# Last sequence of a fused Mamba-2, memory-pool and MLP layer: another order of the last step on every engine

### What does this kernel compute?

```python
xn = _layernorm(x)
# _L0_attn_ref(xn)
y = _mamba2(_rmsnorm(xn, norm_w), ...)            # recurrence, gating by silu(z), rmsnorm, out_w
h = jax.nn.relu(y @ scorer_w1.T)
scores = jax.nn.sigmoid((h @ scorer_w2.T)[..., 0])
pool, prio, counts = _update_memory(y, scores, summ_w, ...)   # the best 50 tokens by score, over 0.5
retrieve_mask = (jnp.mean(scores, axis=1) > TAU2) & (counts > 0)
q = y @ q_w.T;  k = pool @ k_w.T;  v = pool @ v_w.T
attn = jax.nn.softmax(jnp.where(memory_mask, einsum('btd,bpd->btp', q, k) * scale, -1e9))
retrieved = einsum('btp,bpd->btd', attn, v)
gate = jax.nn.sigmoid(concatenate([y, retrieved]) @ gate_w.T)
s = xn + y + gate * retrieved * retrieve_mask
# _L0_ffn_ref(xn): weights of +1 and -1, 256 -> 512 -> 512 -> 128
g = _silu(s2 * dense(k2, 2 * relu(s1 * dense(k1, 2 * relu(s0 * dense(k0, [xn, -xn]))))))
return x + s * g
```

### What was edited?

Only the last step changes. On TensorE the decay segments, the last recurrence, its gating and its output projection come first; the two MLP layers of the last sequence come later, with the four quarters of layer 2 and then layer 3 set between the products of the last pools. ScalarE, VectorE and GpSimd follow the same order. The pools, attentions and retrievals of the last sequences get other PSUM banks, with other waits. The retrieval mask rm gets a column for each sequence, and the function choose is split into count_ranks and place, which for sequence b - 2 stand on either side of the last gating.

```diff
@@ -177,7 +177,7 @@
         key = sb("key", [P, T])
         th = sb("th", [P, T])
         msum = sb("msum", [P, NB])
-        rm = sb("rm", [P, 1])
+        rm = sb("rm", [P, NB])
         keyc = sb("keyc", [P, TJ])
@@ -212,7 +212,7 @@
         def pX(r):
-            return pG if r == NB - 1 else bank[5]
+            return {NB - 2: pA, NB - 1: pG}.get(r, bank[5])
         def pS(b, k):
@@ -220,11 +220,11 @@
         def pW(r):
-            return {NB - 4: pA, NB - 3: pA, NB - 2: pB, NB - 1: bank[5]}.get(r, pG)
+            return {NB - 3: pB, NB - 2: bank[5], NB - 1: pA}.get(r, pG)
         def pR(r):
-            return {NB - 4: pY, NB - 2: pY, NB - 1: bank[0]}.get(r, bank[1])
+            return {NB - 4: pY, NB - 3: pB, NB - 2: bank[5], NB - 1: pA}.get(r, bank[1])
@@ -482,7 +482,7 @@
                 if has(b, 1):
                     pe.wait_ge(S["craw_ready"], 2 * b + 4)
                 else:
-                    pe.wait_ge(S["h_ready"], b)
+                    pe.wait_ge(S["yT_ready"], b)
                 for j in range(TJ):
                     o = pO[:, j * D:(j + 1) * D]
@@ -499,8 +499,11 @@
             def scorer_row(b):
                 pe.wait_ge(S["h_ready"], b + 1)
-                if not has(b, 1):
+                if b == NB - 1:
                     pe.wait_ge(S["mix_ready"], 3 * NB)
+                    pe.wait_ge(S["atT_ready"], NB - 3)
+                elif b == NB - 2:
+                    pe.wait_ge(S["decay_ready"], 3 * NB - 1)
                 elif has(b, -1):
                     pe.wait_ge(S["m_ready"], b)
                     pe.wait_ge(S["vv_ready"], b)
@@ -568,13 +571,9 @@
             def logits(r):
-                if r == NB - 4:
-                    pe.wait_ge(S["decay_ready"], 3 * NB - 1)
-                elif r == NB - 3:
-                    pe.wait_ge(S["atT_ready"], r)
-                elif r == NB - 2:
+                if r == NB - 3:
                     pe.wait_ge(S["rt_ready"], NB)
-                elif r == NB - 1:
+                elif r >= NB - 2:
                     pe.wait_ge(S["vv_ready"], r)
                 else:
                     pe.wait_ge(S["mix_ready"], 3 * (r + ATTEND) + 3)
@@ -600,13 +599,9 @@
                 pe.wait_ge(S["atT_ready"], r + 1)
                 if r == NB - 4:
                     pe.wait_ge(S["ysum_ready"], 2 * NB)
-                elif r == NB - 2:
-                    pe.wait_ge(S["fin0_ready"], r - 1)
-                elif r == NB - 1:
-                    pe.wait_ge(S["glin_ready"], TJ * NB)
-                else:
-                    pe.wait_ge(S["h2_hi_ready"], 2 * min(r + BLEND, NB))
-                    pe.wait_ge(S["h2_lo_ready"], 2 * min(r + BLEND, NB))
+                elif r < NB - 4:
+                    pe.wait_ge(S["h2_hi_ready"], 2 * (r + BLEND))
+                    pe.wait_ge(S["h2_lo_ready"], 2 * (r + BLEND))
                 pe.wait_ge(S["vv_ready"], r + 1)
                 for j in range(TJ):
@@ -679,49 +674,49 @@
                 x_by_token(b)
                 out_proj(b - 1)
+                segment(b, 0)
+                segment(b, 1)
+                scores(b)
+                segment(b, 2)
+                key_T(b - 2)
                 layer3(b - 1)
                 sum_squares(b - 1)
-                scores(b)
-                segment(b, 0)
-                segment(b, 1)
-                retrieve(b - 4)
-                segment(b, 2)
-                layer1(b, par, 0)
-                key_T(b - 2)
+                recur(b)
+                logits(b - 3)
                 y_T(b - 1)
-                logits(b - 3)
-                layer1(b, par, 1)
+                out_proj(b)
                 scorer(b - 1)
-                recur(b)
                 gather(b - 2)
-                layer2(b, 0, (0,))
-                pool_vectors(b - 2)
-                attention_T(b - 3)
-                layer2(b, 0, (1,))
-                out_proj(b)
-                layer2(b, 1, (0,))
                 sum_squares(b)
                 scorer_row(b - 1)
-                layer2(b, 1, (1,))
+                retrieve(b - 4)
+                y_T(b)
+                pool_vectors(b - 2)
+                key_T(b - 1)
+                attention_T(b - 3)
+                scorer(b)
                 logits(b - 2)
-                y_T(b)
-                key_T(b - 1)
-                layer3(b)
-                scorer(b)
+                scorer_row(b)
+                layer1(b, par, 0)
+                layer1(b, par, 1)
+                gather(b - 1)
+                key_T(b)
                 retrieve(b - 3)
-                scorer_row(b)
-                gather(b - 1)
+                pool_vectors(b - 1)
+                layer2(b, 0, (0,))
                 attention_T(b - 2)
-                key_T(b)
-                pool_vectors(b - 1)
-                retrieve(b - 2)
                 gather(b)
                 logits(b - 1)
+                layer2(b, 0, (1,))
+                retrieve(b - 2)
                 pool_vectors(b)
+                layer2(b, 1, (0,))
+                logits(b)
                 attention_T(b - 1)
-                logits(b)
+                layer2(b, 1, (1,))
+                attention_T(b)
                 retrieve(b - 1)
-                attention_T(b)
+                layer3(b)
                 retrieve(b)
@@ -852,7 +847,7 @@
                 act.wait_ge(S["vv_done"], r + 1)
                 go(m_all[:, r, :], pX(r)[:, 64:64 + POOL], ACT.Copy).then_inc(S["m_ready"], 1)
                 act.wait_ge(S["rm_ready"], r + 1)
-                go(vv_all[:, r, :], pX(r)[0:POOL, P:P + 2 * D], ACT.Copy, scale=rm[0:POOL, :]).then_inc(S["vv_ready"], 1)
+                go(vv_all[:, r, :], pX(r)[0:POOL, P:P + 2 * D], ACT.Copy, scale=rm[0:POOL, r:r + 1]).then_inc(S["vv_ready"], 1)
             def soft_exp(r):
                 act.wait_ge(S["mn_ready"], r + 1)
@@ -935,43 +930,43 @@
             def last_step(b, par, half):
                 x_out(b)
                 squares(b - 1)
-                mlp_tanh(b - 1)
                 decay_exp(b, 0)
                 decay_exp(b, 1)
                 mean_score(b - 2)
-                gate_tanh(b - 4)
...
-                mean_score(b - 1)
-                y_out(b)
-                hidden_high(b, 1, 1)
-                y_T_out(b)
+                scorer_out(b)
                 soft_exp(b - 2)
-                scorer_out(b)
-                mlp_tanh(b)
+                mean_score(b)
+                hidden_high(b, 0, 0)
+                hidden_high(b, 0, 1)
+                chosen_out(b - 1)
                 gate_tanh(b - 3)
-                chosen_out(b - 1)
+                vectors_out(b - 1)
                 attention_out(b - 2)
-                mean_score(b)
-                vectors_out(b - 1)
-                gate_tanh(b - 2)
                 chosen_out(b)
                 soft_exp(b - 1)
+                hidden_high(b, 1, 0)
+                gate_tanh(b - 2)
                 vectors_out(b)
+                soft_exp(b)
                 attention_out(b - 1)
-                soft_exp(b)
+                hidden_high(b, 1, 1)
+                attention_out(b)
                 gate_tanh(b - 1)
-                attention_out(b)
+                mlp_tanh(b)
                 gate_tanh(b)
@@ -1146,7 +1141,7 @@
                 dve.wait_ge(S["keyT_done"], r)
                 v.tensor_scalar(key[:, :], pX(r)[:, T:2 * T], SATURATED, None, ALU.min).then_inc(S["key_ready"], 1)
-            def choose(r):
+            def count_ranks(r):
                 dve.wait_ge(S["keyT_done"], r + 1)
@@ -1155,10 +1150,11 @@
                 for j in range(TJ):
                     v.scalar_tensor_tensor(beats[:, j, :], key[:, :], keyc[:, j:j + 1], earlier[:, j, :], ALU.subtract, ALU.is_gt,
                                            accum_out=rank[:, j:j + 1]).then_inc(S["rank_ready"], 1)
+
+            def place(r):
                 v.tensor_scalar(chosen[:, :], keyc[:, :], 0.0, None, ALU.is_gt).then_inc(S["chosen_ready"], 1)
-                dve.wait_ge(S["vv_ready"], r)
                 dve.wait_ge(S["th_ready"], r + 1)
-                v.tensor_scalar(rm[:, :], msum[:, r:r + 1], MEAN_TH, None, ALU.is_gt).then_inc(S["rm_ready"], 1)
+                v.tensor_scalar(rm[:, r:r + 1], msum[:, r:r + 1], MEAN_TH, None, ALU.is_gt).then_inc(S["rm_ready"], 1)
                 dve.wait_ge(S["s_done"], r)
                 dve.wait_ge(S["oh_bf_ready"], r)
                 dve.wait_ge(S["chosen_ready"], r + 1)
@@ -1166,6 +1162,10 @@
                 for j in range(TJ):
                     v.tensor_scalar(onehot[:, j, :], slots[:, :], rank[:, j:j + 1], chosen[:, j:j + 1], ALU.is_equal, ALU.mult)\
                         .then_inc(S["onehot_ready"], 1)
+
+            def choose(r):
+                count_ranks(r)
+                place(r)
             def least(r):
@@ -1265,35 +1265,36 @@
             def last_step(b, par, half):
                 keys(b - 2)
-                mean_square(b - 1)
                 mixing(b, 0)
```

(81 more changed lines are left out.)

### What did one profiled run look like?

The page is one execution under the profiler, slowest core; times in us unless marked ns, Lnnn a source line. Parts: engine busy times, 40 slices in busy tenths (PEclk is TensorE's granted clock), DMA queues, the critical chain, the costliest instruction groups (busy, mean ns, idle before and its releaser), DMA issues.

```text
span 406.7 us, 8749 instructions
## 1 busy us (share of the span) xinstructions
PE 355.7 (87%) x2600; PEld 253.4 (62%) x2616; DVE 304.3 (75%) x839; ACT 242.6 (60%) x659; POOL 290.5 (71%) x786
## 2 busy tenths in 40 slices
PE   1368979899999999999999999999999999998894
PEld 1235665666776667675767666676767576656563
DVE  2884778888879597977889797969797787954522
ACT  2323666767676676757676667657676767552521
POOL 5975758677768787887869787878778796651452
PEclk9999999999999899998999999989999899998955
DMA  5200000000000101010000101010000000000000
GB/s 115 62 1 16 1 14 2 17 2 15 2 14 2 29 1 29 2 27 2 25 5 1 28 3 28 2 28 2 17 0 16 3 11 6 14 15 2 1 26 27
DMA packets 14759, 6.22 MB, mean 15 GB/s; under 512 B 4180, under 2 KB 14712, under 8 KB 14712
## 3 DMA queue, kind: packets, MB, share of 16 engines
q1 hardware_dynamic: 12648, 5.64, 5.1%
q10 hardware_dynamic: 2064, 0.02, 0.3%
HBM read 3.36 MB, written 2.10 MB: 13 GB/s over the span
## 4 chain that ended last, share of the span: by engine, by line
POOL 27%; PE 26%; DVE 23%; issue 13%; ACT 9%; DMA 1%; POOLq 0%; DVEq 0%; ACTq 0%
DVE acc L1083 7%; ACT h_hi L799 3%; DVE h_lo L1110 3%; PE bank L612 3%; POOL sp L1402 2%; POOL sp L1401 2%; PE bank L614 2%; POOL base L1442 2%; DVE yg L1130 2%; POOL dtx L1379 2%; POOL fin L1458 2%; PE bank L478 2%; DVE ysum L1124 1%; DVE mix L1118 1%; DVE beats L1156 1%
## 5 line engine op out<-in xcount | busy, mean ns | idle before, releaser
L1083 DVE SCALAR_TENSOR_TENSOR acc<-bank,cw,acc 128x253 f32<-128x253 f32 (+2 forms) x192 | 78.4, 472 | 1.2 <-ACT acc L770 1.2
L1110 DVE SCALAR_TENSOR_TENSOR h_lo<-bank,h_hi 128x512 f16<-128x512 f32 x64 | 44.1, 688 | 22.9 <-ACT h_hi L799 22.1
L534 PE MATMUL bank<-h_hi,k 128*128 128x256 f16 x256 | 60.5, 276 | 0.0
L535 PE MATMUL bank<-h_lo,k 128*128 128x256 f16 x256 | 60.1, 275 | 0.0
L1118 DVE TENSOR_TENSOR mix<-decay,bank 128x512 f32<-128x512 f32 x48 | 31.4, 682 | 16.7 <-ACT decay L805 16.7
L799 ACT ACTIVATE h_hi<-bank 128x512 f16<-128x512 f32 x64 | 37.9, 592 | 7.4 <-PE bank L535 5.6
L805 ACT ACTIVATE decay<-bank 128x512 f32<-128x512 f32 x48 | 29.0, 606 | 17.2 <-PE bank L453 10.8
L534 PEld LDWEIGHTS bank<-h_hi,k 128*128 128x128 f16 x256 | 26.0, 102 | 12.3 <-issue 9.9
L770 ACT ACTIVATE acc<-bank,cb_sb,cw 128x256 f32<-128x256 f32 x64 | 31.2, 576 | 1.9 <-PE bank L401 1.8
L1402 POOL TENSOR_TENSOR sp<-sp 128x8 f32<-128x8 f32 x112 | 24.2, 216 | 8.8
L1401 POOL TENSOR_TENSOR sp<-sp,nums 128x8 f32<-128x8 f32 x112 | 23.9, 213 | 8.8
(11 more groups left out here) (230 smaller groups left out, 1137.0 us busy)
## 6 DMA issues: line engine op xcount, KB each, us to landing
xall<-in_L_attn_x SPq DMA_DIRECT2D x16, 128.0 KB, 2.3
out<-obuf SPq DMA_DIRECT2D x16, 128.0 KB, 1.9
seg_r<-parts SPq DMA_DIRECT2D x48, 2.0 KB
inw_ld<-in_L_attn_in_w SPq DMA_DIRECT2D x1, 384.0 KB
k_ld<-in_L_ffn_k SPq DMA_DIRECT2D x1, 256.0 KB, 3.0
seg_l<-parts SPq DMA_DIRECT2D x16, 6.0 KB
outw_ld<-in_L_attn_out_w SPq DMA_DIRECT2D x1, 128.0 KB, 4.3
gatew_ld<-in_L_attn_gate_w SPq DMA_DIRECT2D x1, 128.0 KB, 3.9
```

The costliest lines, as they stand in the source:

```text
L534: mm(o, k1_16[:, k, m * P:(m + 1) * P], h1_hi[:, k, :], start=k == 0, stop=False)
L535: last = mm(o, k1_16[:, k, m * P:(m + 1) * P], h1_lo[:, k, :], start=False, stop=k == FB - 1)
L1083: v.scalar_tensor_tensor(acc[:, c, late:], src[:, i * T:(i + 1) * T - late], cw[:, c, k:k + 1], acc[:, c, late:], ALU.mult, ALU.add).then_ ...
L1110: v.scalar_tensor_tensor(lo[:, c, :], F[half][:, :].rearrange("p (c t) -> p c t", c=2), 0.0, hi[:, c, :], ALU.max, ALU.subtract).then_inc( ...
```

### How fast was the old version?

| | before |
|---|---|
| median of 3 runs | 410.33 us (409.27 to 410.62) |
| the profiled execution | 408.46 us, span 406.7 us |
| TensorE (PE) matmuls busy | 355.7 us, 87% |
| VectorE (DVE) busy | 304.3 us, 75% |
| GpSimd (POOL) busy | 290.5 us, 71% |
| ScalarE (ACT) busy | 242.6 us, 60% |
| mean granted TensorE clock | 0.954 of full speed |

### Did it help?

Faster: a run takes 2.8% less time than it did.

| | before | after |
|---|---|---|
| median | 409.8 us (408.26 to 410.62) | 399.23 us (396.05 to 404.26) |
| ratio of the runs | 1 | 0.972, 95% interval 0.9647 to 0.9794 |
| profiled execution, span | 408.46 us, 406.7 us | 398.32 us, 396.6 us |
| mean granted TensorE clock | 0.954 | 0.977 |
| TensorE matmuls busy | 355.7 us | 351.7 us |

The kernel is faster by 2.8%: 10.6 us by the medians of all executions, and 11.5 us (409.8 against 398.32 us) by the medians behind the ratio. Runs more than 1.5% above the fastest of their kernel are left out of every ratio here, as the 404.26 us of the kernel after.

The account below looks back on a forecast made before the run. The prediction took the last step's end to be bound by TensorE at half clock. TensorE ending near 394 us instead of 402 us, with new gaps about offset, gave 7 to 8 us gone: 403.0 us, range 399.0 to 408.5.

Parts of the forecast that it names:

- the end before: End of the last step, old order: 15.45 us of narrow matmuls at half clock, about 8 us at full, 7.5 us winnable.
- 19 us of TensorE work behind the last scorer row: End of the last step: estimated TensorE work left after that row, putting its end near 394 us instead of 402 us.
- the allowance for half clock and for gaps: Last step: part of the end still at half clock; 3 to 4 us new opening gaps, about as much given back.
- the last scorer row to come near 370 us: Last step: recurrence starting near 358 us instead of 364.30 us brings this row from 381.63 us to near 370 us.
- The other term: Idle time: 3 to 4 us new from recurrence to last scorer row, about as much given back in the pool chains.
- The strongest way to the other side: Opening: gaps drop the clock, narrow matmuls run twice as long, chains queue; end at about 412 us; slower overall 0.10.
- the density of the fp16 quarters: End of the last step: dense MLP quarters between narrow matmuls were expected to hold most of it near full clock.

### Why the prediction had the mechanism but was short on the size

**Main cause.** In the two traces the last step became 11.15 us shorter, for the most part because TensorE kept its full clock (1.00, 2.4 GHz) up to its last matmul at 391.93 us. Before, the clock had stood at half (1.2 GHz) from about 386.5 us on, and for some 3 us around 371 us. The same matmuls took 43.87 us before and 35.57 us after: 8.30 us of clock. Another 2.89 us are idle time of TensorE, 4.93 us before and 2.04 us after. The last step began 1.05 us later in the profiled execution after, by chance, so that the spans differ by 10.1 us; the medians differ by 10.6 us, and the ratio is 0.972 (0.9647 to 0.9794).

**What holds the clock: work between the matmuls of the last pools, here the quarters of layer 2.** A quarter is 8 fp16 matmuls of 256 columns, about 0.87 us at full clock. With the quarters left out of the new order, the clock fell to 0.50 at 380 us, and with about 3.5 us of work less the kernel took 400.3 and 400.8 us, ratio 0.9798 (0.9737 to 0.9858) to the kernel before, in two executions, and 409.2 and 409.3 us in two others. With four extra dense quarters put into the end of the old order the clock stayed at 1.00, and the kernel took 405.19 us against 408.8 us although it does 3.5 us more. With the quarters of the new order in one block the kernel took 402.7 and 404.8 us, a ratio of 0.9867 (0.9797 to 0.9936), and in two other executions 409.1 and 409.4 us: the earlier recurrence without the spread brought less than half of the gain.

**Where the forecast was right.** It said that the end before was bound by TensorE at half clock, with 7.5 us to win there. The traces show 8.30 us for the whole last step, the 3 us around 371 us included, and the dense quarters in the old order about 7.1 us (3.6 us faster with 3.5 us more work). It put 19 us of TensorE work behind the last scorer row, the product that ends the scoring of the last sequence; from 372.81 us, where that row ended, to 391.93 us are 19.1 us, with 0.59 us of idle time in them.

**Where it failed: the allowance for half clock and for gaps.** The forecast took the last scorer row to come near 370 us and TensorE to end near 394 us. The row itself (0.69 us) and 19 us of work lead to 389.7 us, so about 4.3 us were left for the part of the end that would still run at half clock. In the profiled execution no stretch of the end did. Of these 4.3 us, 2.1 us went back because the row started at 372.12 us: the last recurrence ran at 360.62 us and not at 358 us. Within the last step it came 4.73 us earlier than before, where 6.3 us had been estimated, and the step itself began 1.05 us later. From the recurrence to the row it took 11.5 us, with 12 us forecast. So TensorE ended at 391.93 us, 2.1 us ahead of the forecast.

The other term was idle time. The forecast expected 3 to 4 us of new gaps between the last recurrence and the last scorer row, and as much given back in the pool chains, so nothing in sum. In that stretch TensorE sat idle for 0.95 us, where it had been 2.35 us before: the 1.72 us wait for the one-hot columns of sequence b - 2 is gone. Over the whole last step the idle time fell by 2.89 us. So the saving came out at 10.6 us by the medians where 7.3 us was forecast.

The strongest way to the other side was half clock in the opening, the part up to the last scorer row, through new gaps. It did not come about in the traced execution of the kernel after: the clock is 1.00 throughout. It did in the trace of the new order with the quarters in one block, an execution of 409.08 us, where the clock was 0.50 from 370.1 to 387.1 us and fell well before the block began. The four executions of the kernel after run from 396.05 to 404.26 us, at mean granted clocks of 0.948 to 0.984; how often it keeps the clock to the end isn't shown, and that its traced execution did may be luck in part.

**A reason that held only in part.** The forecast gave the density of the fp16 quarters as what holds the clock. It read this from the stretch of 368 to 374 us before, with layer 2 in it, at a clock of 0.72, and from stretches around it at full clock that it called dense; the one ahead, 362 to 368 us, was busy for only 4.28 of 6 us. In that trace a quarter ran from 368.03 to 369.06 us and the clock fell all the same, at about 369.4 us, 1.9 us behind the end of the 1.72 us gap; it was back at full at 372.9 us, after the next quarter. With each quarter replaced by four narrow fp32 matmuls of about the same length the new order took 398.21 us, ratio 0.9731 (0.9669 to 0.9794), at full clock to the end; there it was enough to leave no gaps behind 374 us. In the old order, with a gap of 0.92 us ahead of the last pools, the two kinds of filler came out far apart: with dense ones the clock held (405.19 us against 408.8 us), with narrow ones in the same places it was 0.50 from 386.3 us on (415.73 us against 408.18 us). The fall in that trace came just before the first narrow filler began at 386.31 us, so it shows that narrow work did not bring the clock back, and not that it could not have kept it. The four narrow fillers, of 1.6 to 1.9 us each at half clock, account for about 7.1 of the 7.55 us that this kernel lost.

**What stays open.** The time of the kernel with the quarters in one block does not tell its lost clock from its gaps. Which of the two kinds of filler keeps the clock in more of the runs of the new order wasn't tried, nor whether a narrow filler that comes before the fall keeps the clock in the old order. The clock readings are from one traced execution of each kernel, and no run tells which part of the new order took away which idle time.

### What carries over to other kernels?

Read the granted clock by stretch before reordering: in a tail of narrow matmuls at 0.50, where TensorE is busy in nearly every microsecond, one half of a retrieve took 2.07 us in place of 1.13 us, and 15.45 us of such work was worth about 7 us here. Work that is needed anyway and whose results are wanted late is best kept for the waits in such a tail: spread between the narrow products it gave 2.8% with the recurrence first, and in one block 1.3%, the latter by two of four executions. Dense fillers held the clock in the traces of both orders, narrow ones only in that of the new.

### What did the runs show of the hardware?

- Narrow fp32 matmuls kept the full clock, and at the end of the old order did not bring it back. In the new order with narrow fillers the clock was 1.00 with TensorE busy in full from 377 to 389 us. In the old order with narrow fillers it was 0.50 from 386.3 us, with TensorE busy 3.00 of 3 us in each stretch to 404 us, and did not rise before the last matmul. In the kernel before it rose from half at about 372.9 us, with a dense quarter from 370.8 us and the start of an output projection ahead of the rise. Dense work need not stand directly ahead: in the trace with narrow fillers the clock rose at 369.2 us within the fp32 products of the recurrence, 2.5 us behind the last matmul of layer 1 (fp16, to 366.68 us).
- On this the Trainium skill, page "TensorE: Matmul & The Clock Gate", section "Part 1: The HAM clock gate", says that the array's default state is throttled and that activity releases the throttle. The trace agrees for the dense quarter just named; for the narrow fp32 matmuls that ran without a gap at 0.50 from 386.3 to 404 us it does not, and there the measurement decides.
- Gaps far shorter than the stretch at half clock that followed them were ahead of these falls: 1.72 us at 365.8 us and 0.92 us at 383.5 us in the kernel before, 0.60 and 0.50 us in the new order without quarters. But the kernel after kept its clock past gaps of 0.95 and 0.59 us, so a gap does not always lead to a fall.
- The same order of work does not always give the same clock. The opening of the old order ran at 1.00 from 359.0 to 368 us in the kernel before and at 0.50 from 359.0 to 369.1 us in the trace with narrow fillers, which first stand at 386.31 us.
